# Expert outputs scaled by carried gates and added into the output by accumulating scatters in sequence

### What is the reference?

```python
def step(y, params):
    W1e, b1e, W2e, b2e, ge = params
    h = gelu(einsum('bld,df->blf', x, W1e) + b1e, approximate=False)
    out = einsum('blf,fd->bld', h, W2e) + b2e
    return (y + ge[..., None] * out, None)
# ge: softmax probability of expert e where it is in the token's top 2, else 0
y, _ = scan(step, zeros_like(x), (W1, b1, W2, b2, gate_e))
...
h = h + _L0_ffn_ref(_layernorm(h), ...)
```

### What does the change do?

`pair_rows`, the read-back and the pass over it are gone. A token's destination is now its row of `out`, and its gate travels in the next column of its row (`b_gate`); `t_across` keeps a tile's gates, `t_biased` multiplies the tile by them, and `t_place` adds the tile into `out` by a scatter with `compute_op=add`, which waits until the scatter before it has landed. Rows that pad a tile have a destination out of bounds and are dropped. The residual is stored to `out` beforehand (`st_rows`): image by image, the last three before tile 15. The exponentials of the last three images, one operation amid the tiles before, are three operations among the first tiles (`b_ex_own`). The lines that declare or free buffers and semaphores are left out.

```diff
+        STORED = B - 3
+
+        def st_rows(sp, j, done):
+            sp.wait_ge(s["pool_r"], j + 1)
+            sp.dma_start(out[ds(j, 1), :, :].rearrange("b (t p) e -> p (b t) e", p=P),
+                         hr[:, ds(TT * j, TT), :]).then_inc(s[done], 16)
...
                 if t == NEARLY:
                     second(t - 1, *before)
+                    for j in range(STORED, B):
+                        st_rows(sp, j, "st_hlast")
                     sp.wait_ge(s["r_tab"], 1)
...
-            sp.wait_ge(s["r_hot"], 1)
...
-            for m in range(NB):
-                sp.wait_ge(s[f"m_sc{NB - 1 - m}"], counts[m])
-            for c in range(NC):
-                for k, row in ((0, 0), (1, FIRST)):
-                    sp.dma_start(pair[k][c], pair_d[row:row + NTOK, :].rearrange("(p t) e -> p t e", t=NT)
-                                 [:, c * CT:(c + 1) * CT, :]).then_inc(s[f"ld_p{c}"], 16)
-            for c in range(NC):
-                sp.wait_ge(s["c_out"], c + 1)
-                sp.dma_start(out.rearrange("b (t p) e -> p (b t) e", p=P)[:, c * CT:(c + 1) * CT, :],
-                             hr[:, c * CT:(c + 1) * CT, :]).then_inc(s["out_done"], 16)
-            sp.wait_ge(s["out_done"], 16 * NC)
...
@@ t_down (TensorE)
-            wait_prev(pe, s["m_y"], t)
+            wait_prev(pe, s["m_sum"], t)
...
@@ moe_scalar (ScalarE): the exponentials amid the tiles and the gating of second choices
-                if t == NEARLY + NREST // 2:
-                    act.wait_ge(s["dve_ls"], B)
-                    own = ex[:, NT - DEFER * TT:NT, :]
-                    nc.scalar.activation(own, own, ACT.Exp).then_inc(s["act_ex"], 1)
-                    nc.scalar.activation(warm[:, :], epsc[:, 0:1], ACT.Gelu)
-            act.wait_ge(s["r_hot"], 2)
-            for c in range(NC):
-                act.wait_ge(s[f"ld_p{c}"], 32)
-                for t in range(CT):
-                    last = nc.scalar.activation(pair[1][c][:, t, :], pair[1][c][:, t, :], ACT.Copy,
-                                                scale=r_gate[1][:, c * CT + t:c * CT + t + 1])
-                last.then_inc(s["c_gated"], 1)
...
@@ t_across (VectorE)
+            V.tensor_scalar(gate_of[:, t:t + 1], xt[t % NB][:, E + 1:E + 2], 0.0, None, ALU.add)
...
@@ t_biased (VectorE)
-            V.tensor_tensor(ysum[r][:, :], Y[1], ysum[r][:, :], ALU.add).then_inc(s["m_y"], 1)
+            V.tensor_tensor(ysum[r][:, :], Y[1], ysum[r][:, :], ALU.add).then_inc(s["m_sum"], 1)
+            dve.wait_ge(s["m_sum"], t + 1)
+            V.tensor_scalar(ysum[r][:, :], ysum[r][:, :], gate_of[:, t:t + 1], None, ALU.mult).then_inc(s["m_y"], 1)
...
@@ moe_vector (VectorE)
-            dve.wait_ge(s["pool_r"], B)
-            for c in range(NC):
-                dve.wait_ge(s[f"ld_p{c}"], 32)
-                for t in range(c * CT, (c + 1) * CT):
-                    last = V.scalar_tensor_tensor(hr[:, t, :], pair[0][c][:, t - c * CT, :], r_gate[0][:, t:t + 1],
-                                                  hr[:, t, :], ALU.mult, ALU.add)
-                last.then_inc(s["c_first"], 1)
-                h = hr[:, c * CT:(c + 1) * CT, :]
-                dve.wait_ge(s["c_gated"], c + 1)
-                dve.wait_ge(s["c_first"], c + 1)
-                V.tensor_tensor(h, h, pair[1][c], ALU.add).then_inc(s["c_out"], 1)
...
         def t_place(pool, t):
+            if t == 0:
+                pool.wait_ge(s["st_h"], 16 * STORED)
+            else:
+                pool.wait_ge(s[f"m_sc{(t - 1) % NB}"], 16 * ((t - 1) // NB) + 16)
+            if t == NEARLY:
+                pool.wait_ge(s["st_hlast"], 16 * (B - STORED))
             pool.wait_ge(s["m_y"], t + 1)
-            nc.gpsimd.indirect_dma_start(pair_d, bass.IndirectOffsetOnAxis(t_dst[:, t:t + 1], 0),
-                                         ysum[t % NB][:, :], None).then_inc(s[f"m_sc{t % NB}"], 16)
+            nc.gpsimd.indirect_dma_start(out_rows, bass.IndirectOffsetOnAxis(t_dst[:, t:t + 1], 0),
+                                         ysum[t % NB][:, :], None, bounds_check=NTOK - 1, oob_is_err=False,
+                                         compute_op=ALU.add).then_inc(s[f"m_sc{t % NB}"], 16)
...
@@ SP's step, at its end
+                if on(-3):
+                    st_rows(sp, i - 3, "st_h")
...
+            def b_ex_own(j):
+                act.wait_ge(s["dve_ls"], j + 1)
+                own = ex[:, TT * j:TT * j + TT, :]
+                nc.scalar.activation(own, own, ACT.Exp).then_inc(s["act_ex"], 1)
+                nc.scalar.activation(warm[:, :], epsc[:, 0:1], ACT.Gelu)
...
+            def b_gate(j, p):
+                n = 3 * j
+                dve.wait_ge(s["act_ex"], j + 1)
+                dve.wait_ge(s[f"st_id{p}"], 16 * TOPK * TT * half(j, p) + 16)
+                mine = ex[:, ds(TT * j, TT), :]
+                top, second = (xr[p][:, :, k, E + 1] for k in range(TOPK))
+                nc.vector.tensor_reduce(gsum[:, :], mine[:, :, 0:NE], AX.X, ALU.add).then_inc(s["dve_gate"], 1)
+                dve.wait_ge(s["dve_gate"], n + 1)
+                nc.vector.reciprocal(top, gsum[:, :]).then_inc(s["dve_gate"], 1)
+                dve.wait_ge(s["dve_gate"], n + 2)
+                nc.vector.tensor_tensor(second, mine[:, :, NE + 1], top, ALU.mult).then_inc(s["dve_gate"], 1)
+
             def step(i, p, on):
                 q = 1 - p
+                if on(-4):
+                    b_gate(i - 4, p)
...
@@ b_vid (GpSimd), ahead of the scatters into slot_rows
+                pool.wait_ge(s["dve_gate"], 3 * j + 3)
```

More of the change, by code:

```diff
@@ L63, in vit_tower @@
     RW, PR = E + 16, 16
-    OFF = 2 * NT * P + P + 2 * P * PR
     EPS = 1e-5
@@ L79, in vit_tower @@
     NW = 3
-    NTOK, FIRST = NT * P, NT * P + P
+    NTOK = NT * P
     bias_d = nc.dram_tensor("expert_biases", (NE, P, FC + E), fp32).ap()
-    pair_d = nc.dram_tensor("pair_rows", (2 * OFF, E), fp32).ap()
+    out_rows = out.rearrange("b t e -> (b t) e")
     ctx = ExitStack()
@@ L249, in vit_tower @@
         iota = sb("iota", [P, P])
-        r_gates = sb("r_gates", [P, TOPK, NT])
-        r_gate = [r_gates[:, k, :] for k in range(2)]
+        gsum = sb("gsum", [P, TT])
         tot = sb("tot", [P, NE + 1])
@@ L258, in vit_tower @@
         xtT = [late([P, NK, P]) for p in range(2)]
-        r_sum = late([P, NT])
-        r_tr = [late([P, 4], i32) for k in range(3)]
-        r_trf = late([P, 4])
+        gate_of = late([P, NTILE])
         r_ci = late([P, NE], i32)
@@ L288, in vit_tower @@
         bias = [under_q0([P, FC + E]) for w in range(NW)]
[L289 to L296, removed]
         BK = ps("BK", [P, 8, 512])
@@ L318, in vit_tower @@
                  "m_x0 m_x1 m_x2 m_x3 m_wa0 m_wa1 m_wa2 m_wb0 m_wb1 m_wb2 m_f0 m_f1 m_f2 m_f3 m_tr m_xT m_s1 m_gelu m_s2 m_y "
-                 "m_sc0 m_sc1 m_sc2 m_sc3 ld_p0 ld_p1 ld_p2 ld_p3 ld_p4 ld_p5 ld_p6 ld_p7 c_first c_out c_gated "
-                 "out_done dve_lane st_bias m_b0 m_b1 m_b2 r_hot").split()
+                 "m_sc0 m_sc1 m_sc2 m_sc3 st_h st_hlast dve_gate "
+                 "dve_lane st_bias m_b0 m_b1 m_b2 m_sum").split()
         s = {n: sem(n) for n in names}
@@ L417, in moe_loads @@
             second(NTILE - 1, *before)
-            sp.wait_ge(s["r_hot"], 1)
-            counts = [sp.value_load(r_tr[2][0:1, m:m + 1], min_val=16 * (PAIRS // NB), max_val=16 * (NTILE // NB + 1))
-                      for m in range(NB)]
-            for m in range(NB):
-                sp.wait_ge(s[f"m_sc{NB - 1 - m}"], counts[m])
-            for c in range(NC):
-                for k, row in ((0, 0), (1, FIRST)):
-                    sp.dma_start(pair[k][c], pair_d[row:row + NTOK, :].rearrange("(p t) e -> p t e", t=NT)
-                                 [:, c * CT:(c + 1) * CT, :]).then_inc(s[f"ld_p{c}"], 16)
-            for c in range(NC):
-                sp.wait_ge(s["c_out"], c + 1)
-                sp.dma_start(out.rearrange("b (t p) e -> p (b t) e", p=P)[:, c * CT:(c + 1) * CT, :],
-                             hr[:, c * CT:(c + 1) * CT, :]).then_inc(s["out_done"], 16)
-            sp.wait_ge(s["out_done"], 16 * NC)
             for b in range(NB):
@@ L624, in table_lists @@
                 .then_inc(s["r_tab"], 1)
-            V.tensor_scalar(offm[:, NEARLY:NTILE], r_dup, pid[:, 0:1], float(OFF), ALU.is_gt, ALU.mult)
+            V.tensor_scalar(offm[:, NEARLY:NTILE], r_dup, pid[:, 0:1], float(NTOK), ALU.is_gt, ALU.mult)
         def t_across(dve, t):
@@ L1388, in drain @@
                 b_onT(j)
+                b_ex_own(l)
                 b_yb(j)
@@ L1398, in drain @@
                 early_rows(act, 7)
+                b_ex_own(k)
                 t_gelu(act, 5)
@@ L1405, in drain @@
                         early_rows(act, t + 3)
+                    if t == 7:
+                        b_ex_own(j)
             copies()
@@ L1440, in _ @@
                 nc.vector.memset(padded[:, :], 0)
-            nc.vector.memset(step4[:, :, :], 2.0 * TT)
```

(12 more changed lines are left out.)

### Where does the old version spend its time?

The page is one execution under the profiler, slowest core; times in us unless marked ns, Lnnn a source line. Parts: engine busy times, 40 slices in busy tenths (PEclk is TensorE's granted clock), DMA queues, the critical chain, the costliest instruction groups (busy, mean ns, idle before and its releaser), DMA issues.

```text
span 785.6 us, 22653 instructions
## 1 busy us (share of the span) xinstructions
PE 694.5 (88%) x7823; PEld 596.4 (76%) x7823; DVE 459.2 (58%) x1322; ACT 372.9 (47%) x892; POOL 389.8 (50%) x599
## 2 busy tenths in 40 slices
PE   0795689999999999999888999899999999999970
PEld 0583467776777777777657999899999999999970
DVE  7301345688888888888775764344444444443448
ACT  0232246676666666666563434343344354433344
POOL 6771123547777777777674554344334433443320
PEclk9996569999999999999899999999999999999995
DMA  7785534444444444444419543748338325499159
GB/s 207 137 114 140 156 81 112 93 113 109 108 108 111 107 106 113 113 113 114 94 48 282 157 121 103 214 141 235 99 108 233 109 85 150 120 290 236 50 182 326
DMA packets 96795, 110.69 MB, mean 141 GB/s; under 512 B 18625, under 2 KB 85186, under 8 KB 96386
## 3 DMA queue, kind: packets, MB, share of 16 engines
q1 hardware_dynamic: 79202, 79.56, 39.6%
q0 software_dynamic: 11792, 27.18, 11.6%
q10 hardware_dynamic: 5712, 2.79, 2.3%
HBM read 142.13 MB, written 33.96 MB: 224 GB/s over the span
## 4 chain that ended last, share of the span: by engine, by line
PE 57%; POOL 13%; DVE 12%; issue 10%; DMA 2%; ACT 2%; SPq 1%; POOLq 1%; DVEq 0%; ACTq 0%
PE BK L484 20%; PE BK L472 20%; POOL pixels L1789 4%; PE BK L806 4%; PE BK L893 3%; PE BK L934 3%; PE BK L913 2%; POOL slot_rows L1857 2%; POOL rs L1806 2%; DVE negmax L1527 2%; POOL hr L1846 1%; DVE hr L672 1%; PE BK L945 1%; PE BK L458 1%; DVE hr L678 1%
## 5 line engine op out<-in xcount | busy, mean ns | idle before, releaser
L508 ACT ACTIVATE pixels<-BK,shared 128x128 f32<-128x128 f32 x474 | 130.7, 375 | 204.0 <-PE BK L472 167.5
L472 PE MATMUL BK<-pixels,shared 64*128 64x128 f32 x2844 | 176.5, 274 | 4.9 <-issue 3.7
L484 PE MATMUL BK<-shared,pixels 64*128 64x192 f32 x1896 | 174.8, 328 | 4.1 <-DVE pixels L648 2.2
L472 PEld LDWEIGHTS BK<-pixels,shared 64*128 64x128 f32 x2844 | 172.9, 189 | 5.9 <-issue 5.8
L682 POOL DMA_INDIRECT pair_rows<-pixels x79 | 77.8, 984 | 191.9 <-DVE pixels L648 185.6
L484 PEld LDWEIGHTS BK<-shared,pixels 64*128 64x128 f32 x1896 | 155.7, 188 | 6.0 <-issue 6.0
L1527 DVE TENSOR_REDUCE negmax<-BK 128x6 f32<-128x1536 f32 x64 | 112.4, 1757 | 26.4 <-PE BK L913 25.2
L1278 ACT ACTIVATE shared<-BK 128x1536 f32<-128x1536 f32 x64 | 92.7, 1449 | 10.5 <-PE BK L934 9.9
L1857 POOL DMA_INDIRECT slot_rows<-xr,adr x64 | 64.8, 1012 | 36.6 <-issue 13.8
L647 DVE TENSOR_TENSOR pixels<-BK,shared 128x192 f32<-128x192 f32 x79 | 28.2, 357 | 72.6 <-PE BK L484 72.3
L634 DVE TENSOR_TENSOR pixels<-pixels 128x1 int32<-128x1 f32 x64 | 10.2, 159 | 90.3 <-PE BK L458 90.3
(11 more groups left out here) (237 smaller groups left out, 1072.1 us busy)
## 6 DMA issues: line engine op xcount, KB each, us to landing
shared<-ew SPq DMA_DIRECT2D x158, 288.0 KB
shared<-ew SPq DMA_DIRECT2D x79, 576.0 KB
shared<-qk_parts SPq DMA_DIRECT2D x112, 96.0 KB
shared<-expert_biases SPq DMA_DIRECT2D x79, 99.0 KB
pixels<-slot_rows POOLq DMA_DIRECT2D x64, 104.0 KB
qk_parts<-shared SPq DMA_DIRECT2D x32, 192.0 KB, 2.0
shared<-qk_parts SPq DMA_DIRECT2D x16, 288.0 KB
shared<-pair_rows SPq DMA_DIRECT2D x12, 384.0 KB, 7.5
```

Source lines behind the costliest of these rows:

```text
L472: last = nc.tensor.matmul(hidden(t)[h * HC + c], w1h[w][rows, (k + h) % NK, c * P:(c + 1) * P], xtT[p][rows, k, :], start=(c == 0 and k == ...
L484: last = nc.tensor.matmul(Y[h], hT[p][rows, c * P:(c + 1) * P], w2b[w][rows, c, :], start=(c == 0), stop=(c == FC - 1))
L508: last = nc.scalar.activation(hT[p][:, c * P:(c + 1) * P], hidden(t)[c], ACT.Gelu, bias=bias[w][:, c:c + 1])
```

### How long did it take before?

| | us |
|---|---|
| time, median of three runs | 786.51 |
| time of the profiled execution | 787.27 |
| span of the profiled execution | 785.6 |
| TensorE busy (share of the span) | 694.5 (88%) |
| VectorE busy | 459.2 (58%) |
| ScalarE busy | 372.9 (47%) |
| GpSimd busy | 389.8 (50%) |

### What did the forecast say?

The prediction took TensorE to bound the expert tiles, with the read-back tail setting the end. Its sum: 786.5 - 18 (tail) + 2 (gates, exponentials, waits) = 770.5 us, range 765 to 800.

### What happened to the run time?

Change in run time: +7.4%.

With the change the kernel takes 842.34 us (median of ten runs, 836.22 to 848.42), against 785.02 us for the kernel before (median of ten, 782.0 to 787.79). The ratio is 1.0738 with an interval of 1.07 to 1.0776: slower by 57 us.

The account below looks back on a forecast made before the run.

Parts of the forecast that it names:

- What bounds the stage: Expert tiles: TensorE busy for all 50.00 us from 550 to 600 us, scatters of neighbouring tiles 4.13 us apart.
- The tail: After the last tile's sum: 22.1 us of read-back, gating, adding and storing shrink to about 4.2 us, 18 us saved.
- The round trip: Each scatter waiting for the previous landing: an estimated 3.8 us, fitting into the 4.13 us of a tile.
- the 2.80 us: Plain scatter's issue and landing, read from a read-back starting at 755.29 after an issue at 752.49.
- The addition: Scatter's read of its destination, estimated at one microsecond more than a plain scatter.
- The four buffers: Expert tiles: four buffers were to absorb late landings of the scatters.
- The way to slower that was named: Tiles: second trip of 1.84 us makes 4.64 us per scatter, about 806 us; slower by over 1%: 0.24.
- The start: Attention's end and first tiles: gate operations, two further exponentials with function switches, GpSimd's new waits; 2 us charged.

### Why was the prediction wrong?

The main cause of the measured outcome: each adding scatter has to wait until the one before has landed, and its round trip, from one start to the next, is longer than the 4.13 us that TensorE needs for a tile, so that a stage that was bound by TensorE is now bound by a chain of landings, at 5.13 us per tile instead of 4.18. Over the 68 tiles between the scatters of tile 10 and tile 78 that is 64.4 us. It takes the wait and the addition together. With the wait alone added to the kernel before, whose scatters only write, the kernel took 786.74 us against 784.29. With adding scatters that alternate between two target tensors, so that two are under way, it took 780.01. With the wait kept and the addition left out it took 790.33, and the same 68 tiles lost 15.4 us; with both it took 842.34.

Point by point:

- **What bounds the stage.** TensorE at 4.13 us per tile: right for the kernel before, and in the run with two targets it is so again, with scatters 4.11 to 4.15 us apart and TensorE busy for all 50.00 us from 550 to 600 us.
- **The tail.** 18 us were to be saved by dropping the read-back of `pair_rows`; from the start of the last scatter to the end it was 16.3 (5.56 us instead of 21.86). The term was nearly right. The last scatter has next to no rows to write and lands after 2.7 us; the other 2.9 us pass on GpSimd before the kernel ends.
- **The round trip, the step that failed.** It was put at 3.8 us, 2.80 us for a plain scatter and an estimated microsecond for the read of the destination, and so to fit into the 4.13 us of a tile. What the runs showed in its place is 4.43 us (median) with nearly all weight reloads left out, and 5.13 us on average with them. Term by term:
  - By what the traces show the 2.80 us were not a landing. They were read from the start of the read-back after the last scatter ahead of it. With only the wait added, the kernel before starts its read-back 2.26 us after such a scatter, which lands after 3.0 us; in both kernels the read-back follows the queue's last weight load by 2.6 us (752.64 to 755.29, and 758.10 to 760.69). That a late plain scatter then followed its predecessor after 2.63 us makes the value nearly right, but by luck, and only while few other transfers run.
  - Half a microsecond was left out. Late plain scatters of the kernel with the addition left out are 3.18 us apart: 0.8 us instead of 0.3 pass between a landing and the next scatter, likely for the bounds check.
  - The addition was put at one microsecond, which no row stood behind. From 3.18 to 4.43 us it is about 1.25; the issue alone occupies GpSimd 0.6 us longer, 1.60 us against 0.99 for a plain scatter.
  - The weight loads were left out of the sum altogether. With nearly all of them gone the kernel took 801.98 us (DMA share 0.28 from 600 to 650 us) instead of 842.34 (0.61), and the mean distance was 4.51 instead of 5.13; with them the single distances, up to the last tiles, which hold next to no rows, are 4.3 to 7.9 us.
- **The four buffers.** They were to absorb late landings. That is right for a chain that is faster than the stage: in the run with the wait and without the addition, 15 of 44 late scatters came over 5 us after their predecessor, up to 8.38, and the next ones caught up at 3.2 to 3.3 us. A chain whose quiet round trip is 4.43 us does not catch up with tiles of 4.13, so each late landing is paid for.
- **The way to slower that was named.** A round trip of 4.64 us, because the addition takes a second trip, and 806 us, had the right mechanism and nearly the size of a run with few weight loads (801.98), and missed the load on top. The size is partly luck: its 1.84 us for a second trip came from the misread 2.80, and stands in for about 1.25 of the addition and 0.55 of the longer step between scatters. Slower by over 1% was given 24%.
- **The start.** 2 us were charged, 10.0 us were lost up to the scatter of tile 10. In the four runs made from the kernel after it was 6.0 to 8.4 us. The run with two targets, in which scatters waited for a landing for 7.2 us in all, still loses 7.1 us there. In the trace ScalarE loads tables six times for the three exponentials, 7.7 us together, and the second and third of these pairs stand directly ahead of activations of the early tiles; GpSimd's waits stand between the scatters into the sorted table. How the loss divides among these was not tried.

The addition could not simply be left to run unordered: two tiles can hold the same token. The Trainium skill, "DMA: Bandwidth & Descriptors", section "Rules for kernel authors", says that an accumulating DMA reads its destination and writes it later, with nothing holding the bytes in between, and that the next one has to wait for its semaphore. No run here leaves that wait out on one and the same tensor.

Moving the fetches of later tiles from GpSimd's queue to ScalarE's changed nothing: 843.36 against 842.34 us, 5.13 us between scatters in both. The same page of the Trainium skill, section "Issuing engines are not separate DMA queues", says that transfers run on the same 16 DMA engines whichever engine starts them. The two times agree with that.

### What carries over to other kernels?

An operation that is turned from "several under way" into "one after the other" has to be priced by its whole round trip, issue, landing and the step to the next one, under the load of the stage it runs in, and that mean has to be compared with the period of the stage; buffers help only if the chain is faster on average. A round trip is read from a row that names the landing as what ended a wait; that something starts after a scatter does not show that it waited for it. Here a saving of 16 us once stood against 1 us in each of some 70 tiles; two independent targets brought the pace back, so the number of scatters under way is what to look at before the addition is given up. Whether anything is left of the gain (780.01 against 784.29 us) once the two targets are brought together was not tried.

### What did the runs show of the hardware that had not been expected?

- An adding scatter of 128 rows of 768 bytes occupies GpSimd for 1.60 us (median of 79), the same scatter without the addition, bounds check kept, for 0.99.
- In sequence, late scatters followed each other after 2.63 us (plain), 3.18 us (plain, with a bounds check) and 4.43 us (adding, with a bounds check; median of the run with few weight loads).
- An adding scatter with next to nothing to write still holds up the next: the last five of the kernel after moved 0.01 MB together, landed after 2.7 us and started 3.46 to 3.48 us apart.
- A plain scatter in sequence came round in 2.63 us while the DMA engines were busy for 0.21 of the time, and in 5.10 us beside weight loads, at 0.86: the same kind of transfer, about twice as long.
- With two adding scatters under way, on two tensors, the pace was TensorE's 4.13 us again although the DMA share from 550 to 600 us rose to 0.59 from 0.47 in the kernel before.
